# Comparing with lane numbers held in PSUM, and a scaling that moves from ScalarE to VectorE

## The diff under test

A tile of lane numbers in SBUF is made once by VectorE (the partition's number, and that plus 128, along each row) and turned by TensorE into PSUM, where it is kept in bf16 for the loop. All comparisons of VectorE in the loop read it in place of `iota_lane` in SBUF. The one-hot scaled by the third part of the weight is made by VectorE, by comparison and product in one instruction, in place of ScalarE. TensorE waits for it with a semaphore of its own.

```diff
+        number = pg.sb("pair_number", [P, 2, P], BF16, ctx)
+        lane_ps = ctx.enter_context(nc.psum_tensor("pair_lane_ps", [P, 512], FP32))
+        lane_words = lane_ps[:, :].bitcast(BF16)
+        lane = lane_words[0:EP, 0:2 * P]
...
             pe.sem_inc(free, 4)
+            pe.wait_ge(numbered, 1)
+            for n in range(2):
+                last = nc.tensor.transpose(lane_words[:, n * P:(n + 1) * P], number[:, n, :], pg.ident16[:, :])
+            last.then_inc(turned, 1)
             pe.wait_ge(zeroed, 1)
...
                     pe.wait_ge(weights_hot, STRIDE * i + n + 1)
+                    pe.wait_ge(third_hot, STRIDE * i + n + 1)
                     for c in range(3):
...
-                    for c in range(3):
+                    for c in range(2):
                         last = nc.scalar.activation(weight_hot[:, s, c, :], lane_hot[:, s, :], ACT.Copy,
                                                     scale=pg.weight_part[:, c, bass.ds(j, 1)])
...
+            for n in range(2):
+                last = nc.vector.tensor_scalar(number[:, n, :], pg.lane_no[:, 0:1].broadcast_to([P, P]), float(n * P),
+                                               None, ALU.add)
+            last.then_inc(numbered, 1)
+            dve.wait_ge(turned, 1)
...
-                    nc.vector.tensor_scalar(lane_hot[:, s, :], pg.iota_lane[0:EP, 0:P],
+                    nc.vector.tensor_scalar(lane_hot[:, s, :], lane[:, 0:P],
                                             pg.pair_lane[:, bass.ds(j, 1)], None, ALU.is_equal).then_inc(lanes_hot, 1)
-                    nc.vector.tensor_scalar(tile_hot[:, s, :], pg.iota_lane[0:EP, :],
+                    nc.vector.tensor_scalar(tile_hot[:, s, :], lane[:, 0:PT],
                                             pg.pair_tile[:, bass.ds(j, 1)], None, ALU.is_equal)
                     for c in range(2):
-                        last = nc.vector.tensor_scalar(key_hot[:, s, c, :], pg.iota_lane[0:EP, 0:P],
+                        last = nc.vector.tensor_scalar(key_hot[:, s, c, :], lane[:, 0:P],
                                                        pg.pair_lane[:, bass.ds(j, 1)], pg.key_part[:, c, bass.ds(j, 1)],
                                                        ALU.is_equal, ALU.mult)
                     last.then_inc(keys_hot, 1)
+                    nc.vector.tensor_scalar(weight_hot[:, s, 2, :], lane[:, 0:P],
+                                            pg.pair_lane[:, bass.ds(j, 1)], pg.weight_part[:, 2, bass.ds(j, 1)],
+                                            ALU.is_equal, ALU.mult).then_inc(third_hot, 1)
```

More of the change, by code:

```diff
@@ L398, in order_pairs @@
         slots_ps = ctx.enter_context(nc.psum_tensor("pair_slots_ps", [P, 3, 512], FP32))
-        lanes_hot, keys_hot, weights_hot, free, zeroed, placed, comp_in, chain = (
+        number = pg.sb("pair_number", [P, 2, P], BF16, ctx)
+        lane_ps = ctx.enter_context(nc.psum_tensor("pair_lane_ps", [P, 512], FP32))
+        lane_words = lane_ps[:, :].bitcast(BF16)
+        lane = lane_words[0:EP, 0:2 * P]
+        numbered, turned = (ctx.enter_context(nc.semaphore(f"pair_{n}")) for n in ("numbered", "number_turned"))
+        lanes_hot, keys_hot, weights_hot, third_hot, free, zeroed, placed, comp_in, chain = (
             ctx.enter_context(nc.semaphore(n)) for n in (
-                "pair_lanes_hot", "pair_keys_hot", "pair_weights_hot", "pair_hot_free", "pair_zeroed", "pair_placed",
+                "pair_lanes_hot", "pair_keys_hot", "pair_weights_hot", "pair_third_hot", "pair_hot_free", "pair_zeroed", "pair_placed",
                 "pair_comp_in", "pair_chain"))
```

## The program it belongs to

```python
coef = comp[etypes]
m = coef[:, 0, None] * hb[0][src]
for b in range(1, basis.shape[0]):
    m = m + coef[:, b, None] * hb[b][src]
m = m * norm[:, None]
agg = jax.ops.segment_sum(m, dst, num_segments=n)
```

## Where the time went without the edit

| | before |
|---|---|
| time, median of 3 runs | 2409.85 us (2409.26 to 2410.84) |
| the profiled execution, its own time | 2415.58 us |
| its span | 2413.8 us |
| VectorE busy | 1843.4 us (76%), 3710 instructions |
| ScalarE busy | 1464.5 us (61%), 2278 instructions |
| TensorE busy | 2077.6 us (86%), 11379 instructions |
| first and last start of a lane one-hot | 71.6 and 215.6 us |
| first and last start of a weight scaling | 72.0 and 218.0 us |
| first and last start of a scatter in all | 77.5 and 718.7 us |

### One profiled run, no edit

The page is one execution under the profiler, slowest core; times in us unless marked ns, Lnnn a source line. Parts: engine busy times, 40 slices in busy tenths (PEclk is TensorE's granted clock), DMA queues, the critical chain, the costliest instruction groups (busy, mean ns, idle before and its releaser), DMA issues. The chain is left out here.

```text
span 2413.8 us, 39160 instructions
## 1 busy us (share of the span) xinstructions
PE 2077.6 (86%) x11379; PEld 1112.6 (46%) x11379; DVE 1843.4 (76%) x3710; ACT 1464.5 (61%) x2278; POOL 1236.1 (51%) x1056
## 2 busy tenths in 40 slices
PE   0785388888989976999999998899999999999965
PEld 0332366655656552444444444445555554555422
DVE  8999888854333345998999984699999999999723
ACT  1799499922112222444444432799999999999822
POOL 0572366613770004333333301588888887888630
PEclk9998799988999987999999999999999999999988
DMA  2410100011214425333333312332222222222000
GB/s 125 146 26 10 53 0 0 0 57 55 75 25 122 119 71 171 106 94 97 93 89 89 93 32 66 100 114 75 78 74 78 74 78 74 69 79 70 22 0 22
DMA packets 81551, 170.18 MB, mean 71 GB/s; under 512 B 17378, under 2 KB 43221, under 8 KB 80449
## 3 DMA queue, kind: packets, MB, share of 16 engines
q0 software_dynamic: 35840, 98.88, 15.0%
q1 hardware_dynamic: 45624, 70.25, 8.6%
HBM read 144.93 MB, written 23.98 MB: 70 GB/s over the span
## 5 line engine op out<-in xcount | busy, mean ns | idle before, releaser
L754 PE MATMUL e_two_ps<-w,e_first 128*128 128x512 bf16 x1408 | 420.4, 380 | 0.1
L529 POOL DMA_INDIRECT sorted_records<-edge_record,slot_row x160 | 210.9, 1318 | 123.3 <-POOLq L654 59.7
L754 PE MATMUL e_two_ps<-w,e_first_low 128*128 128x512 bf16 x704 | 267.3, 380 | 0.0
L1601 POOL TENSOR_TENSOR e_first_low<-e_first 128x1024 bf16<-128x1024 f32 x88 | 250.1, 2842 | 21.8 <-DVE e_first L1792 21.8
L1606 POOL TENSOR_TENSOR e_msg_low<-e_act 128x1024 bf16<-128x1024 f32 x88 | 225.7, 2565 | 56.3 <-DVE e_act L1804 55.5
L571 PE MATMUL pairs_ps<-cell_high,src_hot 128*128 128x144 bf16 x1180 | 166.7, 228 | 88.6 <-POOL cell_rest L589 52.1
L1438 ACT ACTIVATE u_msg<-u_t,slot_record 128x128 f32<-128x128 f32 x528 | 172.9, 391 | 101.0 <-DVE u_t L1477 92.9
L2097 POOL DMA_INDIRECT e_got<-src_table,e_idx x176 | 186.6, 1060 | 70.5 <-issue 35.7
L1357 POOL DMA_INDIRECT u_got<-up_table,u_idx x176 | 168.5, 957 | 76.6 <-issue 41.8
L754 PEld LDWEIGHTS e_two_ps<-w,e_first 128*128 128x128 bf16 x1408 | 134.5, 98 | 148.9 <-issue 2.7
L1403 PE MATMUL u_sum_ps<-u_msg,u_hot 128*125 128x512 f32 x352 | 189.6, 620 | 15.6 <-DVE u_msg L1494 12.6
(11 more groups left out here) (336 smaller groups left out, 5307.0 us busy)
## 6 DMA issues: line engine op xcount, KB each, us to landing
conv_w<-in_L_gnn_basis_dram SPq DMA_DIRECT2D x8, 1024.0 KB, 5.6
sorted_records<-pairs SPq DMA_DIRECT2D x5, 1408.0 KB, 10.9
edge_record<-in_edge_floats_dram SPq DMA_DIRECT2D x2, 3125.0 KB
later_w<-in_L_gnn_W_dram SPq DMA_DIRECT2D x6, 1024.0 KB
attr_parts<-h SPq DMA_DIRECT2D x22, 256.0 KB, 2.2
e_attrT<-attr_parts SPq DMA_DIRECT2D x44, 128.0 KB
e_dst_all<-dst_row SPq DMA_DIRECT2D x44, 125.0 KB
pairs<-in_edge_floats_dram SPq DMA_DIRECT2D x1, 3125.0 KB
```

What stands on the lines that cost most here:

```text
L529: pg.nc.gpsimd.indirect_dma_start(out=pg.sorted, out_offset=bass.IndirectOffsetOnAxis(ap=pg.slot_row[:, j:j + 1], axis=0), in_=pg.edge_rec ...
L754: last = nc.tensor.matmul(out, lhsT, rhs, start=(n == 0), stop=(n == len(pairs) - 1))
L1601: nc.gpsimd.tensor_tensor(first_low[:, r % 2, 2 * u:2 * u + 2, :], full, upper(full), ALU.subtract).then_inc(low1, 1)
```

## A guess before measuring

VectorE alone was to set the ordering loop's pace: 1.23 us a column, 197 us for the loop, 50 us more than now, with about 1 us of setup offset by a shorter ScalarE wait: 2459 us, between 2434 and 2488.

## On the chip

The edit cost 1.9% of the run time.

The kernel after takes 2456.76 us (median of 8 runs, 2453.78 to 2458.39) against 2411.59 us (8 runs, 2409.05 to 2415.43) before: a ratio of 1.0186 (95% interval 1.0175 to 1.0197), or 45 us slower.

The account below looks back on a forecast made before the run.

Parts of the forecast that it names:

- nearly level: Ordering loop before the change: ScalarE busy 39.65 us of 40 with three scalings, VectorE all 40 with four one-hots.
- a shorter wait for ScalarE behind the last column: End of the ordering loop: gives back about the 1 us that the setup adds.
- The forecast's 168 us for such a loop: Ordering loop with five VectorE instructions and PSUM costing nothing: 1.05 us a column, 160 columns in 168 us, against 145.
- its sum of five parts: VectorE's column if PSUM costs nothing: lane one-hot 0.17 us, tile one-hot 0.19, three of the key kind about 0.23: 1.05.
- two elements per cycle: VectorE's comparisons reading 16-bit values from PSUM: rate assumed halfway, giving 1.23 us a column and 197 us for the loop.
- one per cycle: VectorE's slower possible rate from PSUM: a column would take 1.6 us, plus 110 us in all.
- 0.20, 0.25 and three times 0.26 us: VectorE's five instructions a column with the table in PSUM: 1.23 us together, 197 us for the ordering loop.
- The forecast's 50 us more for a loop of 197 us: Ordering loop after the change: 160 columns at 1.23 us take 197 us, 50 us more than now.
- The way to a faster kernel that was named: VectorE reading PSUM: freed of GpSimd's interference, fixed cost cut to 0.17 us an instruction; column 0.85 us, kernel 2401; faster 0.10.

## Looking back

### Why the prediction was right

In the loop that orders the edges, one pass is a column of 125 edges, and its first instruction on VectorE makes the lane one-hot, which has a one at the edge's lane and zeros elsewhere. The change moved the lane numbers that VectorE compares with into PSUM and gave VectorE a fifth instruction a column, taken from ScalarE. The kernel went from 2411.6 to 2456.8 us, 45 us slower; 2459 us had been forecast, with 2434 to 2488 as the range.

The main cause is that VectorE alone sets the pace of the 160-column loop, and that it now needs 1.19 us a column instead of 0.90. From the first to the last lane one-hot 190.9 us pass (72.6 to 263.5) in place of 144.0 (71.6 to 215.6), which is 46.9 us. Adding the 1.0 us of setup, and taking off the 1.5 us by which TensorE's last product now follows the last lane one-hot sooner (1.6 us in place of 3.1), gives 46.4 us; the next stage starts its products just that much later.

Point by point:

- **Relieving ScalarE is worth next to nothing.** The forecast called the two engines nearly level and counted only a shorter wait for ScalarE behind the last column, about 1 us; it measured 1.5. With ScalarE's third scaling left out and VectorE's work unchanged, the kernel took 2409.1 us against 2410.4 (ratio 0.9996, 0.9987 to 1.0006), and from the first to the last lane one-hot 143.0 us passed in place of 144.0. VectorE had set the pace before, although ScalarE was busy for 39.65 of 40 us: with a third less it was busy for 30.84, and VectorE went on at 0.9 us a column.
- **The fifth instruction.** Forecast at 0.23 us from SBUF and 0.26 from PSUM; measured 0.22 and 0.25. With the moved scaling alone, everything read from SBUF, the kernel took 2431.5 us against 2410.4, or 21 us more. The forecast's 168 us for such a loop, with no cost for PSUM, met 167.7 us from the first to the last lane one-hot, in part by luck: its sum of five parts leaves out the scatter, which with five instructions turned out to cost only 0.03 us a column.
- **The slower reads.** The forecast had no row for 16-bit numbers from PSUM and took two elements per cycle, halfway between the four from SBUF and the one that rows of fp32 showed. Measured: 56 ns for 108 more elements, 0.52 ns each, twice the rate of fp32 (1.05 ns each with the same table held as fp32, which made the kernel 2518 us). The Trainium skill, "VectorE: DVE Perf Modes", section "Why PSUM operands drop a tier", says that an operand in PSUM holds VectorE to at most two elements per cycle, and to one in fp32; these runs agree on both. The assumption was a guess between two rates, and much of the forecast hung on it: had one per cycle been taken, the forecast would have been 60 us too high. That it held is luck as far as the rows of the kernel before go.
- **The size.** Forecast 0.20, 0.25 and three times 0.26 us, which is 1.23; measured 0.19, 0.25 and three times 0.25, some 5 us less over the loop. The fixed part of an instruction is a little smaller with the table in PSUM, by the durations: 264 ns less 67 for 128 elements at 0.52 ns leave 197, where 243 less 33 at 0.26 ns leave 210. The forecast's 50 us more for a loop of 197 us takes the loop of before as 147 us, up to TensorE's last product; against the 145 us that it gives for 160 columns it would be 52.
- **The way to a faster kernel that was named** had two halves. The first is real: with the table in PSUM no lane one-hot takes more than 285 ns and no key one-hot more than 336, where from SBUF the longest took 568 and 686 while GpSimd scattered. The Trainium skill, "SBUF — State Buffer", section "Who interferes with whom", says that a VectorE instruction that reads at most one SBUF input and is outside the modes that use two ports does not contend with GpSimd; the trace agrees, with maxima of 285 and 336 ns. Of the second half, a much lower fixed cost, only the 13 ns above came: the way named needed 0.17 us an instruction, and 0.19 to 0.25 were measured.

What the forecast did not have is how the two parts combine; its total did not need it, as it added up the instructions of the kernel after. The table alone cost 8 us (2418.5 against 2410.4) and the moved scaling alone 21, and together they cost 45, not 29. With four instructions a column, the slower reads cost 0.14 us a column (0.944 with the table, 0.80 from SBUF behind the scatter), 23 us over the loop. But from SBUF VectorE lost some 0.10 us a column to the scatter (0.90 us with it, 0.80 behind it) and 2.4 us in the fifth column to a wait for TensorE; with the table alone only 0.6 us of all this was left, and the ended losses paid for 16 of the 23 us. With five instructions the slower reads cost 28 us (1.196 against 1.022 us a column), and from SBUF there was little loss to end: in much of the scatter a column took 1.02 us, the bare sum of its five parts, and 1.05 us on average. So the table costs nearly its full price there: 190.9 less 167.7 us from first to last lane one-hot, 23 us. The traces show that with five instructions the scatters fall in step with the columns for long stretches, two scatters to three columns, and hold an instruction where it delays nothing; where they are out of step, a column took up to 1.27 us. Why the place of the hold matters stays open.

### What to carry to other kernels

An operation moved to relieve an engine has to be charged to the one that takes it, start to start; where two engines look level, leaving work out of one of them shows which sets the pace. A table in PSUM spares VectorE GpSimd's interference, but a one-source 16-bit comparison then takes 0.52 ns an element in place of 0.26. Before moving it, weigh the stalls (the busy stretch against a quiet one, here 0.90 and 0.80 us) against the elements read times 0.26 ns. Measure the stalls with the instructions that the loop will have: one more of them cut the loss here from 0.10 to 0.03 us a column.

### What had not been expected of the hardware

- Interference is not a fixed price per transfer. With four VectorE instructions a column, GpSimd's indirect transfers (one every 1.5 us) cost about 0.10 us a column; with five 0.03, though single instructions were still held for 0.56 us instead of 0.30. In the stretches where five cost nothing, GpSimd's scatters had moved too, from a mean of 1.51 us apart before (1.49, 1.49 and 1.56 in turn) to 1.53 (1.49 and 1.57 in turn).
- A busy time of 40.00 us in 40 does not show that an engine never waits. With the table in PSUM and all three scalings on ScalarE, ScalarE was shown busy for 40.00 us of 40 with 128 instructions, 0.31 us each. In a quiet stretch of the kernel before, 16 of them took 4.76 us in all, which is 0.29 us from start to start. ScalarE's records of 386 ns overlap and cover short waits.
- TensorE's mean granted clock between 100 and 200 us was 1.00 of 2.4 GHz in the kernel before, 0.90 in the kernel after, and 0.50, the level of 1.2 GHz, with the fp32 table; TensorE's busy time in the stretch was 82.81, 72.95 and 73.51 us. The lower clock cost nothing that can be seen: the fp32 table came out at 2518.2 us where the sum of VectorE's times alone gave 2519.
